# Attention probabilities turned by VectorE and DRAM instead of by TensorE

### What does this kernel compute?

```python
h = jnp.maximum(_layernorm(x), 0.0)                          # layer 0
q, k, v = [(h @ W + c).reshape(b, n, 8, 64) for W, c in ((Wq, bq), (Wk, bk), (Wv, bv))]
scores = jnp.einsum('bihd,bjhd->bhij', q, k) / jnp.sqrt(64.) + jnp.where(adj == 0, -1e9, 0.)
weights = jax.nn.softmax(scores, axis=-1)
x = x + jnp.einsum('bhij,bjhd->bihd', weights, v).reshape(b, n, 512)
h = jnp.maximum(_layernorm(x), 0.0)                          # layer 1
x = x + jnp.einsum('nm,bmo->bno', norm_adj, jnp.einsum('bni,io->bno', h, weight)) + bias
```

### Which lines change?

The probabilities are no longer turned by TensorE. The exponent is written back into its score bank, of which there are now four (the two turn banks went into them). VectorE transposes that bank in 32x32 blocks into the SBUF tile blocks. When two 128-row steps, half a head, are there, SyncE's queue stores the tile (128 partitions of 4 KB) to a DRAM tensor, exchange; ScalarE waits for the store and issues the read-back (128 partitions of 4 pieces of 1 KB) into PTLO, which puts the blocks where a full transpose has them. ScalarE then copies the high part from PTLO to PTHI, GpSimd subtracts it from PTLO in place (this subtraction was VectorE's, from PSUM), and TensorE weighs half a head in 256-column products, two blocks of keys to a step. The large groups of other products alternate over the group banks as before, and at the start use the output banks in place of the turn banks. The layer norms, the loads of x (four of 256 KB for one of 1 MB), the residual additions and the stores move to other steps; their amount is the same.

```diff
+HALVES = 2 * HEADS
+
+
+def weighed(n):
+
+    return ((n - 3) // 2, (0, 1)) if n % 2 else (n // 2 - 2, (2, 3))
...
-        probs = sb("probs", [P, 2, TB, TOK])
-        PT = sb("PT", [P, TB, 2, TOK], F32R)
+        blocks = sb("blocks", [P, 2, 2 * DIM])
+        PTLO = sb("PTLO", [P, 4, 4, 2 * TB, 32], F32R)
+        PTHI = sb("PTHI", [P, 2, 2 * TB, 4, 32], F32R)
+        exchange = nc.dram_tensor("exchange", [4, 4, P, 2 * P], F32)
...
-        score_bank = [bank(f"score_bank{i}") for i in range(2)]
-        turn_bank = [bank(f"turn_bank{i}") for i in range(2)]
...
+            def store_blocks(b, k):
+
+                sp.wait_ge(turned, 2 * (HALVES * b + k + 1))
+                sp.dma_start(exchange[k % 4].rearrange("q (c b) e -> (q c) (b e)", b=4),
+                             blocks[:, k % 2]).then_inc(blocks_stored[k % 2], 16)
...
+                for n in range(HEADS * TB):
+                    if n % 2 == 0 and not (last and n // 2 + 1 >= HALVES):
+                        store_blocks(b, n // 2 + 1)
+                    for t in range(TB):
+                        if X_LOAD[t] == n and not last:
+                            if first and t == 0:
+                                sp.wait_ge(psum_ready["A"], TB)
+                            load_x(b + 1, t)
...
-                need(pe, exp_done, g - 1)
+                need(pe, turned, g - 3)
                 for s in (HI, LO):
-                    mm = nc.tensor.matmul(score_bank[i % 2][:], QS[:, pair % 2, h % 2, P * i:P * i + P],
+                    mm = nc.tensor.matmul(score_bank[i][:], QS[:, pair % 2, h % 2, P * i:P * i + P],
                                           KS[:, pair % 2, h % 2, s], start=(s == HI), stop=(s == LO))
                 mm.then_inc(scores_ready, 1)
...
-            def turn(b, h, j):
-
-                k = GB * b + TB * h + j
-                if j == 0:
-                    pe.wait_ge(exp_done, GB * b + TB * (h + 1))
-                need(pe, pt_done, k - 1)
-                for i in range(TB):
-                    mm = nc.tensor.transpose(turn_bank[j % 2][:, P * i:P * i + P],
-                                             probs[:, h % 2, i, P * j:P * j + P], ident[:])
-                mm.then_inc(turned, 1)
-
-            def weigh(b, h, j):
...
+            def weigh(b, n):
+
+                k, blocks_of_j = weighed(n)
+                h, half = k // 2, k % 2
...
-                pe.wait_ge(pt_done, k + 1)
-                for s in (HI, LO):
-                    mm = nc.tensor.matmul(o_bank[h % 2][:], VS[:, j, h].rearrange("p s d -> p (s d)"), PT[:, j, s],
-                                          start=(j == 0 and s == HI), stop=(j == TB - 1 and s == LO))
-                mm.then_inc(pv_done, 1)
+                if n % 2:
+                    pe.wait_ge(pt_done, HALVES * b + k + 1)
+                for j in blocks_of_j:
+                    for s in (HI, LO):
+                        if s == HI:
+                            moving = PTHI[:, k % 2, 2 * j:2 * j + 2].rearrange("p i q r -> p (i q r)")
+                        else:
+                            moving = PTLO[:, k % 4, :, 2 * j:2 * j + 2].rearrange("p q i r -> p i q r")
+                        mm = nc.tensor.matmul(o_bank[h % 2][:, 256 * half:256 * half + 256],
+                                              VS[:, j, h % HEADS].rearrange("p s d -> p (s d)"), moving,
+                                              start=(j == 0 and s == HI), stop=(j == TB - 1 and s == LO))
+                if n % 2 == 0:
+                    mm.then_inc(pv_done, 1)
...
+                        if not first or weighed(TB * h + q)[0] >= 0:
+                            weigh(b, TB * h + q)
...
-                if i == 0:
-                    need(act, turned, TB * (HEADS * b + h - 1))
-                nc.scalar.activation(probs[:, h % 2, i], score_bank[i % 2][:], ACT.Exp, scale=-1.0,
+                nc.scalar.activation(score_bank[i][:], score_bank[i][:], ACT.Exp, scale=-1.0,
                                      bias=nmin[:, h, i:i + 1], accum_out=sums[:, h, i:i + 1]).then_inc(exp_done, 1)
 
-            def pt_hi_part(b, h, j):
-                k = GB * b + TB * h + j
-                act.wait_ge(turned, k + 1)
-                need(act, pv_done, k - 3)
-                nc.scalar.copy(PT[:, j, HI], turn_bank[j % 2][:]).then_inc(pt_hi, 1)
+            def load_blocks(b, k):
+
+                act.wait_ge(blocks_stored[k % 2], 16 * (HALVES // 2 * b + k // 2 + 1))
+                act.dma_start(PTLO[:, k % 4].bitcast(F32).rearrange("p q m r -> p q (m r)"),
+                             exchange[k % 4].rearrange("q p e -> p q e")).then_inc(blocks_loaded[k % 4], 16)
+
+            def pt_hi_part(b, k):
+
+                act.wait_ge(blocks_loaded[k % 4], 16 * (HALVES // 4 * b + k // 4 + 1))
+                need(act, pv_done, HALVES * b + k - 1)
+                nc.scalar.copy(PTHI[:, k % 2].rearrange("p m q r -> p q m r"),
+                               PTLO[:, k % 4].bitcast(F32)).then_inc(pt_hi, 1)
...
-                        if q > 0:
-                            pt_hi_part(b, h, q - 1)
-                        elif h > 0:
-                            pt_hi_part(b, h - 1, TB - 1)
-                        elif not first:
-                            pt_hi_part(b - 1, HEADS - 1, TB - 1)
+                        if q % 2 == 1:
+                            pt_hi_part(b, (TB * h + q) // 2)
...
+                        if q % 2 == 1 and not (last and TB * h + q > 2 * HALVES - 2):
+                            load_blocks(b, (TB * h + q) // 2 + 1)
...
-            def pt_lo_part(b, h, j):
-                dve.wait_ge(pt_hi, GB * b + TB * h + j + 1)
-                nc.vector.tensor_tensor(PT[:, j, LO], turn_bank[j % 2][:], PT[:, j, HI].bitcast(F32),
-                                        ALU.subtract).then_inc(pt_done, 1)
+            def turn(b, m):
+
+                k, i = m // 2, m % TB
+                if m % 2 == 0:
+                    need(dve, blocks_stored[k % 2], 16 * (HALVES // 2 * b + k // 2))
+                dve.wait_ge(exp_done, GB * b + m + 1)
+                to = blocks[:, k % 2].rearrange("p (b j i r) -> p b j i r", b=4, j=TB, i=2)
+                nc.vector.transpose(to[:, :, :, i % 2], score_bank[i][:].rearrange(
+                    "p (j c b) -> p b j c", j=TB, b=4)).then_inc(turned, 1)
...
+                        n = TB * h + q
+                        if not last or n + 3 < GB:
+                            turn(b, n + 3)
...
+            def pt_lo_part(b, k):
+
+                pool.wait_ge(pt_hi, HALVES * b + k + 1)
+                nc.gpsimd.tensor_tensor(PTLO[:, k % 4], PTLO[:, k % 4].bitcast(F32),
+                                        PTHI[:, k % 2].rearrange("p m q r -> p q m r").bitcast(F32),
+                                        ALU.subtract).then_inc(pt_done, 1)
...
+                    if n % 2 == 1:
+                        pt_lo_part(b, n // 2)
```

More of the change, by code:

```diff
@@ L50 @@
          3, 3, 2, 3, 2, 3, 2, 3, 3, 3, 3, 3, 3, 3, 2, 2)
[L52 to L56, removed]
+X1_STATS = ((1, 3), (1, 3), (2, 0), (2, 0))
+X1_APPLY = ((2, 1), (2, 1), (2, 2), (2, 2))
+X1_HI = ((2, 2), (2, 2), (2, 3), (2, 3))
+X1_LO = ((2, 3), (2, 3), (3, 0), (3, 0))
+X_STATS = ((0, 3), (1, 1), (2, 0), (2, 1))
 X_APPLY = ((3, 1), (3, 2), (3, 3), (3, 3))
+X_LOAD = (0, 2, 4, 6)
 BEFORE = tuple(zip([("X", c, 0) for c in range(CB)] + [("K", 0, 0), ("Q", 0, 0)]
@@ L147, in gnn_layers @@
                    var=sb(f"var{n}", [P, TB]), rstd=sb(f"rstd{n}", [P, TB])) for n in range(2)]
-        score_bank = [bank(f"score_bank{i}") for i in range(2)]
-        turn_bank = [bank(f"turn_bank{i}") for i in range(2)]
+        score_bank = [bank(f"score_bank{i}") for i in range(TB)]
         group_bank = [bank(f"group_bank{i}") for i in range(2)]
         o_bank = [bank(f"o_bank{i}") for i in range(2)]
-        x_loaded, acc_loaded = sem("x_loaded"), sem("acc_loaded")
+        x_loaded = [sem(f"x_loaded{t}") for t in range(TB)]
+        acc_loaded = sem("acc_loaded")
         adj_loaded, cols_loaded, rows_loaded = sem("adj_loaded"), sem("cols_loaded"), sem("rows_loaded")
@@ L182, in gnn_layers @@
         turned, pt_hi, pt_done, pv_done = sem("turned"), sem("pt_hi"), sem("pt_done"), sem("pv_done")
+        blocks_stored = [sem(f"blocks_stored{s}") for s in range(2)]
+        blocks_loaded = [sem(f"blocks_loaded{s}") for s in range(4)]
         o_lower, o_done = sem("o_lower"), sem("o_done")
@@ L224, in double_k, with load_acc @@
                 sp.dma_start(KS[0:HD, p % 2, 1].bitcast(F32), KS[HD:P, p % 2, 1].bitcast(F32)).then_inc(k_doubled[p % 2], 16)
-            def load_acc(b):
-                for t in range(TB):
+            def load_acc(b, *rows):
+                for t in rows:
                     need(sp, h1_done, TB * (b - 1) + t + 1)
                     sp.dma_start(acc[:, t], x_rows[b, :, t]).then_inc(acc_loaded, 16)
[L232 to L235, removed]
@@ L237, in batch, with load_x @@
```

(120 more changed lines are left out.)

43 lines of the change are left out of this document (16 added, 27 removed).

### Where does the old version spend its time?

One profiled execution on the slowest core, in us unless ns is written; L12 is line 12 of the kernel. 1 busy time (PEld: TensorE's weight loads), 2 busy tenths in 40 slices (PEclk: granted clock), 3 DMA queues, 4 the chain that ended last, 5 costly groups with the idle time before them and its releaser, 6 DMA issues.

```text
span 3363.7 us, 58922 instructions
## 1 busy us (share of the span) xinstructions
PE 3319.5 (99%) x18448; PEld 2800.0 (83%) x18448; DVE 2712.3 (81%) x5586; ACT 2107.8 (63%) x4369; POOL 560.8 (17%) x455
## 2 busy tenths in 40 slices
PE   7999999999999999999999999999999999999998
PEld 6788888888888888888888888888888888888886
DVE  7878888778887788887788877888778888778875
ACT  5766666666666666666666666666666666666663
POOL 0111111111211111111111111121111111111111
PEclk9999999999999999999999999999999999999999
DMA  4111122111121111211111211112111121111110
GB/s 132 36 55 55 34 59 62 44 50 44 50 62 44 56 44 43 62 52 53 52 38 56 62 44 50 47 47 62 44 56 48 39 62 53 53 50 41 52 51 26
DMA packets 78299, 173.91 MB, mean 52 GB/s; under 512 B 9920, under 2 KB 9920, under 8 KB 78272
## 3 DMA queue, kind: packets, MB, share of 16 engines
q1 hardware_dynamic: 78272, 173.58, 17.6%
HBM read 72.88 MB, written 33.55 MB: 32 GB/s over the span
## 4 chain that ended last, share of the span: by engine, by line
PE 96%; DVE 2%; issue 1%; ACT 0%; DMA 0%; POOL 0%; SPq 0%; POOLq 0%; DVEq 0%; ACTq 0%
PE group_bank L269 52%; PE score_bank L325 14%; PE o_bank L353 14%; PE turn_bank L336 13%; PE group_bank L313 2%; PE o_bank L361 2%; DVE score_bank L595 0%; PE turn_bank L269 0%; DVE H L644 0%; DVE PT L600 0%; DVE KS L572 0%; DVE osum L608 0%; DVE QS L572 0%; DVE hn L639 0%; DVE acc L639 0%
## 5 line engine op out<-in xcount | busy, mean ns | idle before, releaser
L460 ACT ACTIVATE probs<-score_bank,nmin 128x512 f32<-128x512 f32 x1024 | 704.9, 688 | 787.5 <-DVE nmin L595 716.1
L595 DVE CUSTOM_DVE_ANT_0 score_bank<-score_bank,mask 128x512 f32<-128x512 f32 x1024 | 713.8, 697 | 386.1 <-PE score_bank L325 373.5
L353 PE MATMUL o_bank<-PT,VS 128*128 128x512 f32 x2048 | 726.2, 436 | 0.2
L600 DVE TENSOR_TENSOR PT<-turn_bank,PT 128x512 fp32r<-128x512 f32 x1024 | 702.2, 686 | 8.6 <-ACT PT L467 8.6
L467 ACT CAST PT<-turn_bank 128x512 fp32r<-128x512 f32 x1024 | 599.6, 586 | 127.9 <-PE turn_bank L336 109.1
L325 PE MATMUL score_bank<-KS,QS 128*128 128x512 f32 x2048 | 653.7, 401 | 5.5 <-DVE QS L572 5.1
L336 PE MATMUL turn_bank<-ident,probs 128*128 128x128 f32 x4096 | 613.9, 272 | 6.0 <-DVE PT L600 4.3
L336 PEld LDWEIGHTS turn_bank<-ident,probs 128*128 128x128 f32 x4096 | 496.9, 140 | 115.2 <-DVE PT L600 11.1
L325 PEld LDWEIGHTS score_bank<-KS,QS 128*128 128x128 f32 x2048 | 375.5, 189 | 83.6 <-DVE QS L572 6.0
L269 PEld LDWEIGHTS group_bank<-WV,hT 128*128 128x128 f32 x3072 | 396.9, 189 | 25.3
L792 POOL TENSOR_TENSOR acc<-acc,osum 128x512 f32<-128x512 f32 x128 | 166.0, 1297 | 1508.0 <-DVE osum L617 1503.6
(11 more groups left out here) (69 smaller groups left out, 3160.8 us busy)
## 6 DMA issues: line engine op xcount, KB each, us to landing
KS<-KS SPq DMA_DIRECT2D x256, 256.0 KB, 3.7
acc<-in_x_dram SPq DMA_DIRECT2D x128, 256.0 KB, 2.7
out_dram<-res SPq DMA_DIRECT2D x128, 256.0 KB, 2.0
hn<-in_x_dram SPq DMA_DIRECT2D x31, 1024.0 KB, 5.3
hn<-in_x_dram SPq DMA_DIRECT2D x4, 256.0 KB, 3.1
probs<-in_L_gnn_Wk_dram SPq DMA_DIRECT2D x1, 1024.0 KB, 7.5
probs<-in_L_gnn_Wq_dram SPq DMA_DIRECT2D x1, 1024.0 KB, 10.1
mask<-in_adj_dram SPq DMA_DIRECT2D x1, 1024.0 KB, 11.1
```

The lines of the kernel that those rows point to most:

```text
L353: mm = nc.tensor.matmul(o_bank[h % 2][:], VS[:, j, h].rearrange("p s d -> p (s d)"), PT[:, j, s], start=(j == 0 and s == HI), stop=(j == T ...
L460: nc.scalar.activation(probs[:, h % 2, i], score_bank[i % 2][:], ACT.Exp, scale=-1.0, bias=nmin[:, h, i:i + 1], accum_out=sums[:, h, i:i + ...
L595: nc.vector.tensor_tensor_reduce(score_bank[i % 2][:], score_bank[i % 2][:], mask[:, i], 1.0, 3.4e38, ALU.add, ALU.min, nmin[:, h, i:i + 1 ...
L600: nc.vector.tensor_tensor(PT[:, j, LO], turn_bank[j % 2][:], PT[:, j, HI].bitcast(F32), ALU.subtract).then_inc(pt_done, 1)
```

### What were the times without the change?

| | |
|---|---|
| time, median of 3 executions | 3366.87 us (3366.01 to 3367.01) |
| span of the profiled execution | 3363.7 us |
| TensorE matmul busy | 3319.5 us (99%), 18448 instructions |
| VectorE busy | 2712.3 us (81%), 5586 instructions |
| ScalarE busy | 2107.8 us (63%), 4369 instructions |
| GpSimd busy | 560.8 us (17%), 455 instructions |
| DMA | 173.91 MB, mean 52 GB/s |

### What happened to the run time?

The kernel now needs 10.6% more time.

The changed kernel takes 3723.76 us (median of 4, 3721.73 to 3725.81) against 3366.94 us: the ratio is 1.106, with a 95% interval of 1.1045 to 1.1076. It is slower by 357 us.

What follows compares the result with a forecast made beforehand. The limit was to move from TensorE to four resources within about 15% of each other, joined by a chain per half head. About 2720 us with perfect overlap, plus 10 to 12% for waits and interference, gave 3030 us (2830 to 3400).

Steps and rivals of the forecast that it cites:

- TensorE saves the transposes' 613.9 us: Probability transposes on TensorE: removing them lowers its floor from 3319.5 to about 2706 us.
- VectorE stays near 2712 us: VectorE: loses 702.2 us of low-part subtractions, gains 1,024 block transposes at an estimated 0.69 us each.
- may hold up VectorE: GpSimd, 17% busy, takes over the subtractions and may delay VectorE; no size given.
- ScalarE about 2350 us, DMA about 2420 us: ScalarE swaps casts for wider copies and 512 DMA issues, store waits excluded; DMA moves 537 MB more.
- 10 to 12% for waits, on sums that lie within about 15% of each other: Whole kernel: allowance for in-order queue waits and interference among four resources, added to about 2720 us.
- The strongest way to slower: DRAM round trip does not fit: 7 us per half head, kernel near 3600 us; slower overall had chance 0.23.

### Why was the prediction wrong?

The prediction was 3030 us (2830 to 3400) with 0.74 on faster; the kernel took 3723.8 us, 10.6% more than before. The main cause: TensorE, the only full engine before, is now stopped three times in every graph by results that come too late (the copy of K to the other half of the partitions, the second layer's input H, and the normalised hn with a product bank that VectorE has not yet emptied; from 300 to 3500 us it waited 143, 185 and 117 us for them). In the trace it idles 600 of 3724 us, where it idled 44 before. Its granted clock falls to half at each stop; this costs 222 us, most of the 255 us that its busy time lies over a floor of 2869 us (its 3319.5 us of before less 451 us for the transposes). These 855 us, 600 idle and 255 busy, outweigh the 451 us.

No single part made the results late. Each taken alone from the changed kernel gave back: three quarters of the exchange's bytes 141 us, VectorE's transpose set behind its mask instead of ahead of it 115 us, GpSimd's subtraction nearly left out 104 us, the K copies issued ahead of the store in SyncE's queue 74 us. All four together gave 481 us (3243.1 us), faster than the kernel before, though with work left out. Cutting VectorE's layer norms to an eighth of the columns on top gave 125 us more (3117.9 us). So 606 of the 855 us are accounted for by runs; the rest, among it 88 us of wait for H, was not taken apart.

Point by point:

- *TensorE saves the transposes' 613.9 us.* Mis-sized: 451 us. Busy time of a group includes the tail of its last matmul, which overlaps the next group: the four transposes of a step were 0.60 us busy (613.9 over 1,024), but took 0.44 us in the chain of waits. The same page of before had said so: 13% of 3364 us is 437 us. The floor was 2869, not 2706 us.
- *VectorE stays near 2712 us.* It was busy 2855 us. The transposes were judged well (712 ns against 690). Of the 143 us more, 74 are in the normalisations (223.6 us against 149.7), which waited for GpSimd: with GpSimd's subtraction nearly left out they took 658 and 541 ns again instead of 1051 and 758. The prediction had only said that GpSimd "may hold up VectorE".
- *ScalarE about 2350 us, DMA about 2420 us.* Right in kind: ScalarE was busy 2072 us, and 512 issues of 0.37 us are 189 more; the DMA queues took 59.1%, or 2201 us. Neither was full on average. DMA was full in bursts (1.02 in a stretch of 4 us), and a K copy in such a burst landed 6 us after its issue, where from 1500 to 2000 us of the kernel before K copies landed in 3.0 to 4.3 us.
- *10 to 12% for waits, on sums that lie within about 15% of each other.* This is the step that failed. The waits and the half clock were 855 us on 2869, or 30%. The estimate compared sums over the run, and put at nothing that the change moves the layer norms to other steps. But over steps 7 to 11 of each graph VectorE has 20.0 us of work against TensorE's 13.5 us (before 14.8 against 15.5), so TensorE runs up to 9.7 us ahead and then waits for H in step 12, which takes 11.6 us instead of 3.9. Of VectorE's 5.2 us more, 4.6 are layer norm statistics that the change moved into these steps. No run put them back, so how much of the loss is due to that place stays open. With the product that needs H moved two steps later, and fewer pieces for TensorE in the steps ahead of it, the wait for H fell from 185 to 4 us and the kernel was slower still, 3836.9 us: TensorE waited for other results of VectorE.
- *What VectorE does while ScalarE works* had no term in the prediction. Before, the low-part subtraction stood between the mask and the next tile that needs ScalarE, and filled that time; the transpose that replaced it stands ahead of the mask. VectorE's waits for ScalarE were 558 us (300 to 3500 us); with the mask set ahead of the transpose they were 312 us, and the kernel took 3608.3 us.
- *The strongest way to slower: a round trip of over 7 us for a half head, with ScalarE waiting for each store.* The number came true by luck (3724 over 512 is 7.3 us; before it was 6.6, not the 6.5 that was put), the mechanism did not: ScalarE idled 39.7 us for the read-back and TensorE 14.7 us for the low part in the whole run, and ScalarE 15.6 us for the store from 300 to 3500 us. Part of the exchange's harm went through others' transfers: with a quarter of its bytes the wait for K copies fell by 55 us, of 141 us gained in all.

### What carries over to other kernels?

Where one full engine is relieved, compare the engines step by step, not by their sums: here the next limit was a stretch in which another engine had more to do than the relieved one and a result of it was needed at the end. Count work that merely moves to other steps as a change too. Take a saving from the chain of waits, not from a group's busy time. And when work moves to an engine that hands tiles to and fro with another, put it where that engine would wait; setting the mask ahead of the transpose was worth 115 us here, with all work kept.

### What did the runs show of the hardware?

VectorE's tensor_scalar from SBUF to SBUF can be held up whole by a GpSimd tensor_tensor: in the changed kernel 100 of the 256 normalisations ended 0.28 to 0.29 us after a GpSimd instruction did, 53 of them after a subtraction, and the 101 that none overlapped took 533 to 547 ns. Cut to 64 columns they still took 604 and 828 ns on average beside 2.4 us subtractions, and full 512-column rows were back at 541 and 658 ns with the subtractions nearly left out. The Trainium skill, page "SBUF — State Buffer", section "Who interferes with whom", has VectorE's two-port forms of such an instruction and GpSimd share one pair of ports as an exclusive lock; this case's trace agrees, though no row tells in which form the instruction ran.

The granted clock of TensorE fell from 1.00 to 0.50 in stops that left it busy for 0.6 to 0.9 us in a stretch of 4 us, and 4 fully busy us after the stop for H were still at 0.50. The Trainium skill, page "Advanced Engine Details and Errata", section "Clock Domains", says that the array's clock is gated to 1.2 GHz when idle; the trace agrees, and shows that the price is paid after the idle time too.
